# A routed feed-forward kernel: where the mixed slots stand in the sequence, and when a mixed slot's tokens are turned

## The edit

The mixed slots were 14, 16, 18, 21, 23, 25, 28, 30 and 32; they become 15, 17, 19, 22, 24, 26, 28, 30 and 32. So slot 14 becomes a full one, the first mixed slot is the 16th, and the last six stand at distance two. ScalarE's copy of the first part's `w2` for the first mixed slot stays in the slot before it. Where the slot whose tokens are turned is mixed, the turning now comes after two of the eight feature tiles of the layer 2 that it stands in, not after four.

```diff
@@ -48,9 +48,9 @@
 N_TILE = N_FULL + N_MIX
 N_LATE = N_TILE - N_EARLY
 
-MIXED = {N_EARLY + i: (i + 1) * N_MIX // N_LATE for i in range(N_LATE) if (i + 2) * N_MIX // N_LATE > (i + 1) * N_MIX // N_LATE}
+MIXED = {j: m for m, j in enumerate(N_EARLY + 2 * m + 2 + (m > 2) for m in range(N_MIX))}
 FULL = {j: j - sum(i < j for i in MIXED) for j in range(N_TILE) if j not in MIXED}
-assert list(MIXED.values()) == list(range(N_MIX)) and NE <= (NQ - 2) * N_MIX
+assert len(MIXED) == N_MIX and max(MIXED) < N_TILE - 1 and NE <= (NQ - 2) * N_MIX
 
 N_TAB = (N_EARLY, N_FULL - N_EARLY, N_MIX, 2 * N_MIX)
 UNIT = (P, P, 2 * QT, QT)
@@ -704,7 +704,7 @@
             if j == 0:
                 eng.wait_ge(s_w2, 16 * NE)
             for f in range(FM):
-                if f == 4:
+                if f == (2 if then in MIXED else 4):
                     slot_pe_between(eng, then)
                 last = eng.matmul(ps[:, 4 + j % 2, 0:H], shT[u][:, f, :], w2_sb[:, bass.ds(at + f * H, H)], start=f == 0,
                                   stop=f == FM - 1)
@@ -1726,8 +1726,10 @@
                     act_late_T(eng, 0)
                 if j in MIXED:
                     mixed_act_weights(eng, NP * MIXED[j] + 1)
-                elif j == N_EARLY or j - 1 in MIXED and MIXED[j - 1] + 1 < N_MIX:
-                    mixed_act_weights(eng, NP * (MIXED[j - 1] + 1) if j - 1 in MIXED else 0)
+                elif j + 1 == min(MIXED):
+                    mixed_act_weights(eng, 0)
+                elif j - 1 in MIXED and MIXED[j - 1] + 1 < N_MIX:
+                    mixed_act_weights(eng, NP * (MIXED[j - 1] + 1))
                 if j + 1 < N_TILE:
                     slot_act_x_T(eng, j + 1)
                 if j in MIXED:
```

## The computation

```python
x = L0_attn_x                                    # (8, 512, 256)
x = layernorm(x + attn_ref(x, ...))              # norm, masked linear, causal relu attention, ffn of 1024
# the routed part, on the 4096 tokens
aff = x @ centroids.T                            # 8 experts
assign = argmax(aff, axis=1)
order = argsort(assign)
xs, es = x[order], assign[order]
alpha = sigmoid(take_along_axis(aff[order], es[:, None], axis=1))
for e in range(8):
    h = layernorm(xs, ln_g[e], ln_b[e])
    h = relu(h @ w1[e].T + b1[e])                # w1[e]: 1024 x 256
    ye = xs + h @ w2[e].T + b2[e]                # w2[e]: 256 x 1024
    y = y + where((es == e)[:, None], ye, 0)
out = alpha * y + (1 - alpha) * xs               # then back to the order of the tokens
x = layernorm(x + out)
```

## Baseline

| what | value |
|---|---|
| time, median of 3 | 859.84 us |
| profiled execution: its own time | 863.51 us |
| profiled execution: span | 861.7 us |
| TensorE matmuls busy | 837.3 us, 97% of the span |
| VectorE busy | 456.1 us, 53% |
| ScalarE busy | 354.5 us, 41% |
| GpSimd busy | 282.1 us, 33% |
| TensorE idle before layer 1 of mixed slots (L731), from 500 us on | 4.3 us |
| mixed slots' layer 1 on TensorE, first and last start | 683.4 and 833.3 us |

### Profiler output for the unedited kernel

One profiled execution on the slowest core, in us unless ns is written; L12 is line 12 of the kernel. 1 busy time (PEld: TensorE's weight loads), 2 busy tenths in 40 slices (PEclk: granted clock), 3 DMA queues, 4 the chain that ended last, 5 costly groups with the idle time before them and its releaser, 6 DMA issues.

```text
span 861.7 us, 19429 instructions
## 1 busy us (share of the span) xinstructions
PE 837.3 (97%) x7394; PEld 559.6 (65%) x7394; DVE 456.1 (53%) x1334; ACT 354.5 (41%) x591; POOL 282.1 (33%) x392
## 2 busy tenths in 40 slices
PE   8999999999999999999999999999999899999994
PEld 5545576477466557557547646769988676767673
DVE  5465355256256346445528625624687465555552
ACT  1443425523532531631542453323232467565660
POOL 3503021422152060152142225224554444444422
PEclk9999999999999999999999999999999999999998
DMA  6501100020020020010003103333544897988830
GB/s 246 184 2 30 46 2 1 26 75 1 26 75 1 26 74 2 26 41 34 2 27 123 32 19 102 134 135 121 178 151 136 297 344 273 319 303 286 294 121 15
DMA packets 38594, 93.29 MB, mean 108 GB/s; under 512 B 13988, under 2 KB 26917, under 8 KB 30567
## 3 DMA queue, kind: packets, MB, share of 16 engines
q1 hardware_dynamic: 33206, 80.42, 26.4%
q0 software_dynamic: 4864, 11.10, 4.3%
q10 hardware_dynamic: 432, 0.54, 0.2%
HBM read 81.07 MB, written 11.23 MB: 107 GB/s over the span
## 4 chain that ended last, share of the span: by engine, by line
PE 85%; DVE 7%; DMA 2%; issue 2%; SPq 2%; ACT 1%; another core or an unknown queue 0%; POOL 0%; DVEq 0%; POOLq 0%; ACTq 0%
PE ps L598 13%; PE ps L604 12%; PE ps L545 9%; PE ps L569 7%; PE ps L691 7%; PE ps L709 6%; PE ps L731 4%; PE ps L755 4%; PE ps L517 3%; PE ps L577 3%; PE ps L444 3%; PE ps L465 3%; PE ps L473 3%; PE ps L407 2%; DMA wts<-in_w 1%
## 5 line engine op out<-in xcount | busy, mean ns | idle before, releaser
L604 PE MATMUL ps<-ff2T,hT 128*128 128x256 f32 x512 | 121.0, 384 | 0.2 <-ACT hT L1523 0.2
L598 PE MATMUL ps<-x3x,ff1T 128*128 128x512 f32 x256 | 118.8, 604 | 0.1
L1531 ACT ACTIVATE arena<-ps 128x1536 f32<-128x1536 f32 (+3 forms) x49 | 65.1, 1328 | 128.3 <-DVE arena L998 127.8
L604 PEld LDWEIGHTS ps<-ff2T,hT 128*128 128x128 f32 x512 | 94.3, 190 | 16.3 <-issue 3.4
L998 DVE SCALAR_TENSOR_TENSOR arena<-ps,arena 128x512 f32<-128x512 f32 (+4 forms) x59 | 44.9, 767 | 106.4 <-PE ps L545 64.0
L709 PE MATMUL ps<-w_sb,arena 128*128 x400 | 95.6, 382 | 0.0
L709 PEld LDWEIGHTS ps<-w_sb,arena 128*128 128x128 f32 x400 | 72.2, 190 | 16.0 <-issue 8.2
L598 PEld LDWEIGHTS ps<-x3x,ff1T 128*128 128x128 f32 x256 | 45.6, 190 | 52.2 <-issue 49.9
L545 PE MATMUL ps<-arena 32*128 32x512 f32 (+7 forms) x896 | 73.0, 434 | 1.8 <-ACT hT L1017 1.2
L545 PEld LDWEIGHTS ps<-arena 32*128 32x128 f32 x896 | 36.0, 184 | 37.2 <-issue 31.0
L1523 ACT ACTIVATE hT<-ps,col 128x512 f32<-128x512 f32 x64 | 43.8, 685 | 35.7 <-PE ps L598 35.1
(11 more groups left out here) (231 smaller groups left out, 1584.7 us busy)
## 6 DMA issues: line engine op xcount, KB each, us to landing
arena<-in_w SPq DMA_DIRECT2D x27, 1024.0 KB
hT<-in_w SPq DMA_DIRECT2D x16, 1024.0 KB
wts<-in_w SPq DMA_DIRECT2D x9, 1024.0 KB
w_sb<-in_w SPq DMA_DIRECT2D x8, 1024.0 KB, 5.1
token_store<-x SPq DMA_DIRECT2D x8, 520.0 KB, 3.7
arena<-in_x SPq DMA_DIRECT2D x8, 512.0 KB, 3.8
arena<-in_epack SPq DMA_DIRECT2D x18, 134.0 KB
slot_table<-padid POOLq DMA_DIRECT2D x4, 576.0 KB
```

The source lines that it names most:

```text
L598: last = eng.matmul(ps[:, 6 + m % 2, :], ff1T[:, kd, m * P:(m + 1) * P], xT3[:, kd, :], start=kd == 0, stop=kd == KD - 1)
L604: last = eng.matmul(quarter(6, t), hT[:, m, t * P:(t + 1) * P], ff2T[:, m, :], start=m == 0, stop=m == FM - 1)
L1531: eng.activation(o, i, ACT.Relu).then_inc(s_sa, 1)
```

## Expected

The prediction took TensorE, busy for 97% of the span, as the bound. Savings of 1.5 + 2.4 + 1.7 = 5.6 us, plus 1.7 for the earlier turning, sum to 7.3 us: 852.5 us, range 850.8 to 856.0.

## Measured

The edit saved 0.91% of the run time.

The kernel after takes 852.39 us (median of 5 runs, 852.27 to 852.53) against 859.84 us before: 7.45 us less, a ratio of 0.9909 with a 95% interval of 0.9898 to 0.992. The forecast was 852.5 us.

The account below looks back on a forecast made before the run.

Parts of the forecast that it names:

- 5.6 us for the slot order: Around the first mixed slot: a full 15th slot removes two stops and slow matmuls, 1.5 + 2.4 + 1.7 = 5.6 us.
- 1.7 for the earlier turning: At the mixed slots: turning two feature tiles earlier gives 0.9 us of lead, covering ScalarE's late turned tokens, 1.7 us.
- a stop of 1.5 us at a turning: TensorE's stop before a turning, from the first mixed slot's index copy, for which GpSimd idles 8.11 us; expected gone.
- a stop of 2.4 us for weight loads: TensorE's stop before the first mixed slot's layer 1, which waits for its weight loads; expected gone.
- 1.7 us of slow matmuls: First mixed slot's layer 1 after its load stop: matmuls of 1.06 to 1.10 us, not 0.61; 1.7 us lost to the clock.
- earlier lists and a later need: First mixed slot: slot 14's index copy needs only the earlier table, and the loads are needed some 7 us later.
- The six mixed slots at distance two: The last six mixed slots in a row: same load pattern as the earlier threes, which had no wait.
- The named way to a slower result: Six in a row outrun the weight loads; a 2.4 us stop plus slow matmuls returns at two, 861 us; slower: chance 0.03.

## Review

### Why the time was right and two of its terms were not

Two words first: a turning is TensorE's transposition of a slot's tokens (L677), and the load stop is its wait for the three weight loads of the first mixed slot (L731).

The forecast of 852.5 us held: 852.39 us. Its sum was 7.3 us for a measured 7.45, but it was made of 5.6 us for the slot order and 1.7 for the earlier turning, and the chip gave some 4.3 to 4.6 and 3.2 to 3.6. One term was too large and the other too small by about as much, so that the total came within 0.2 us is luck.

**Main cause.** The 7.45 us are two gains of similar size: the new order removes TensorE's stop at the turning of slot 12 and its load stop, and the earlier turning lets each of nine mixed slots start 0.4 us sooner. With the new slot order and the old turning the kernel took 855.97 us, 4.26 less than before (860.23 beside it); added to the earlier turning the order is worth 4.6 (857.0 to 852.39). With the earlier turning and the old order the kernel took 857.0 us, 3.2 less than before; on top of the order the turning is worth 3.58 (855.97 to 852.39).

**The slot order: a later need, and stops that are partly one.** The prediction added a stop of 1.5 us at a turning, a stop of 2.4 us for weight loads and 1.7 us of slow matmuls. The two stops together, 3.9 us, are near the measured 4.26; the third term was not there (below). By the distances between turnings in a second trace of the kernel before and in that of the new order alone, 1.9 us came back at the turning of slot 12 (9.18 to 7.30 us from slot 11's), 2.1 at the load stop (4.37 to 2.23 us from the second half of layer 2 to the mixed layer 1) and 0.3 where the mixed slots stand closer, 4.3 in all. But the two stops are not costs that can be removed one by one, as the prediction had them. In the old order the wait for the first mixed slot's three loads ended near 682 us: its layer 1 started at 681.97 in that second trace, and at 682.00 with the earlier turning alone, where TensorE had lost about 4 us before it and then waited only 0.59. In the new order slot 14 is full and starts at 677.48, 4.5 us earlier. The test was the kernel before with GpSimd's gather for slot 14 put behind other work: it removed the stop at the turning, and the time was not 1.9 us lower but 1.9 us higher (861.97 us), with a load stop of 3.23 us in place of 2.48 and slow matmuls behind it. The wait for the loads did end 1.1 us earlier there, so the arrival is not wholly fixed; it was the slow matmuls, 2.77 us, that turned this into a loss.

**Why the new order cures it.** The prediction named earlier lists and a later need. For the loads the need is what counted. The kernel after issues the first mixed slot's loads at 670.7 to 673.3 us, later than the 669.5 to 670.5 of the old order, and does not wait for them; with SyncE held again for all four tables they were issued at 673.0 to 674.0, and the kernel still took 852.5 us, since they were needed at 684.8 and not at about 677.5. The stop at the turning did come from the list, but not from the wait for the tables alone. With one copy of the list behind that wait, the gather started at 655.0 and stopped nobody (852.5 us); with three copies that share one table entry it started at 655.8, again without a stop there (852.83 us); with three copies that each read their own entry, as in the kernel before, it started at 658.5, and TensorE stopped for 1.7 us. That last form was not run in the new order, so that the separate readings alone make the gather late is argued and not shown.

**The slow matmuls.** The term of 1.7 us was read from one execution that took 863.51 us, 3.67 above its median. In a second trace, of an execution of 860.41 us, a stop of 2.48 us left the clock at full speed (0.63 us per matmul). The term was absent from that execution, which is near the median, and its absence offset the next error. It is not shown how often it occurs: 4 of 17 timed runs of the kernel before lay some 2 us above the median.

**The earlier turning.** The mechanism was right: ScalarE's turned tokens came late to each mixed slot, and two feature tiles of lead covered it in all of them (no such wait is left). The size was too small by half: 1.7 us was the idle time of the waits, 0.2 to 0.3 a slot, and the cost was 0.41 a slot, since a mixed and a full slot together take 15.85 us with it and 16.26 without. Idle time is counted from the end of the last matmul in the records, and matmuls that last 0.38 us start 0.2 us apart; from the last start of layer 2 to the first of layer 1 it was 0.59 us before, and by the 0.41 saved it is some 0.2 after. The Trainium skill (Perfetto Trace Analysis, Tensor Engine Instruction) says that the profiler estimates a matmul's end time. The traces agree that such an end is no measure of the cost: the distances between starts give 0.41 us where the idle time behind the ends gives 0.21.

**The six mixed slots at distance two.** The prediction held that they run without a load stop, and there is none in that stretch. The named way to a slower result, two returning load stops and 861 us, did not come.

**Closer mixed slots.** The new order has one distance of three fewer between mixed slots, which the prediction did not price. From the turning of slot 17 to that of slot 24 the kernel after takes 55.12 us for three mixed and four full slots, which is 7.57 more than three pairs of 15.85; the full slot 14, ahead of the first mixed one, takes 7.24. So a full slot moved from between the mixed ones to ahead of them saves 0.3 us. It fits the whole: from slot 13's turning to slot 33's the kernel with the turning alone took 157.29 us and the kernel after 156.28, of which the load stop explains 0.67. Why a full slot costs more there is not shown.

### What to carry to other kernels

When two stops stand one behind the other on a bound engine, ask what sets the end of the second. If it is an arrival that does not depend on the first, removing the first buys nothing, and only an earlier arrival or a later need moves the end. Price a wait on TensorE by the distance between starts, with and without it, not by the idle time in the records. And compare the profiled execution's own time with the median before summing its rows: here it lay 3.67 us above.

### What the runs showed of the hardware

The clock did not answer to stops of nearly the same length in the same way. After 2.48 us without matmuls before the first mixed slot it stayed at full speed in one execution (0.63 us per matmul), as it did after 1.71 us at the turning of slot 12. After 2.37 us in another the next matmuls took 1.08 us for 3.37 us, at a granted clock of 0.50, and after 2.21 us at a turning, in the kernel with the earlier turning alone, eight matmuls of layer 2 took 3.29 us in place of 1.89, at 0.56. After 3.23 us idle the layer took 6.34 us in place of 3.57, and the granted clock from 675 to 691 us was 0.79. The Trainium skill (TensorE: Matmul & The Clock Gate, What's actually happening) has the slow clock of 1.2 GHz as the default that activity lifts to 2.4. The traces agree with two levels of that ratio: groups of matmuls start 0.85 us apart in the slow stretch (684.26 to 685.12) and 0.43 at full speed.

How long after its issue a small list copy of SyncE could be used differed with how it was issued: a single one was used by the gather 2.1 us after its issue began (652.91 to 655.00), and three for the same 128 rows 5.6 us after (652.88 to 658.51) when each read its own table entry, or 3.1 us (652.68 to 655.78) when one reading served all. The issue itself took 2.73 us against 1.69, which explains 1.0 of these 2.5 us; the rest is not explained.
